# A duo's reciprocal in two halves, and its product after the next maxima are split

### Which function is being tuned?

```
# fourth: block-causal self attention
dots = einsum('bhqd,bhkd->bhqk', q, k) * scale;  dots = where(mask, dots, -inf)
attn = softmax(dots);  out = einsum('bhqk,bhkd->bhqd', attn, v)  @ w_out + b_out
# fifth: latent cross attention; the keys are the context and x together (154 + 512)
kv = concatenate([x, lat], axis=1) @ Wkv
attn = softmax(einsum('bhid,bhjd->bhij', q, k) * scale)
out = einsum('bhij,bhjd->bhid', attn, v)  @ Wout
```

### What was edited?

The reciprocal becomes two instructions of half the columns, with a piece of the next work between them. Unless it is the last duo of a pass, the second half stands behind the scores' maxima at 4.0 (latent) or 6.6 (causal) of the window, and POOL's product stands behind the splitting of the maxima at the end of that window; the eighth duo of a batch item has its product right after the second half.

```diff
             across_put(n, late_den, "den", st, n)
-            across_put(n, late_den + 0.01, "settle", st, n)
+            across_put(n, late_den + 0.01, "shares", st, n, 0)
+            if n + 1 < len(duos):
+                far = 2 * span + (4.01 if duos[min(n + 2, len(duos) - 1)][0] is latent else 6.61)
+                across_put(n, far, "shares", st, n, 1)
+                across_put(n, far + 0.01 if p == 7 else 3 * span - 0.05, "settle", st, n)
+            else:
+                across_put(n, late_den + 0.02, "shares", st, n, 1)
+                across_put(n, late_den + 0.03, "settle", st, n)
...
-                    def settle(n):
-                        if n >= 2:
-                            dve.wait_ge(duo_settled, n - 1)
-                        bk = drain(misc, ("den", n))
-                        dve.reciprocal(share[n % 2], bk[:, :]).then_inc(misc.free, 1)
+                    def shares(n, side):
+                        own = slice(2 * P * side, 2 * P * side + 2 * P)
+                        if side == 0:
+                            if n >= 2:
+                                dve.wait_ge(duo_settled, n - 1)
+                            drain(misc, ("den", n))
+                            dve.reciprocal(share[n % 2][:, own], misc.banks[0][:, own])
+                            return
+                        dve.reciprocal(share[n % 2][:, own], misc.banks[0][:, own]).then_inc(misc.free, 1)
```

More of the change, by code:

```diff
@@ L2112, in _ @@
                             duo_peaks(st, *k)
-                        elif what == "settle":
-                            settle(*k)
+                        elif what == "shares":
+                            shares(*k)
                         elif what == "end b":
```

### What did one profiled run look like?

How to read it: one execution, slowest core, us unless ns; L and a number is a source line. 1 busy time by engine, 2 the same in 40 slices (tenths; PEclk the granted TensorE clock), 3 DMA queues, 4 the chain that set the end, 5 groups by cost and what they waited for, 6 DMA issues and landing times. The chain is left out here.

```text
span 2244.1 us, 33158 instructions
## 1 busy us (share of the span) xinstructions
PE 1979.2 (88%) x12808; PEld 850.8 (38%) x12808; DVE 1290.1 (57%) x2673; ACT 885.0 (39%) x1492; POOL 855.2 (38%) x1130
## 2 busy tenths in 40 slices
PE   7988767899999998979889877678999999989798
PEld 2332445444433332325523324454444333323255
DVE  5654784466666546525546547844666665465254
ACT  2654433243434433422135544332434344334221
POOL 3420321144446665650023203211444466657500
PEclk8999888899999999989969998889999999999899
DMA  3000000100001000000030000001000010000000
GB/s 113 1 1 1 1 1 1 45 1 1 1 1 57 1 1 1 1 1 1 7 116 1 1 1 1 1 1 45 1 1 1 1 57 1 1 1 1 1 1 10
DMA packets 24401, 27.03 MB, mean 12 GB/s; under 512 B 2885, under 2 KB 20398, under 8 KB 23726
## 3 DMA queue, kind: packets, MB, share of 16 engines
q1 hardware_dynamic: 24238, 24.83, 3.5%
HBM read 23.77 MB, written 1.05 MB: 11 GB/s over the span
## 5 line engine op out<-in xcount | busy, mean ns | idle before, releaser
L1881 DVE TENSOR_REDUCE peaks<-psum 128x2 f32<-128x1024 f32 (+3 forms) x320 | 308.1, 972 | 271.0 <-PE psum L1312 185.7
L1537 ACT ACTIVATE arena<-psum 128x1024 f32<-128x1024 f32 (+2 forms) x288 | 281.1, 976 | 286.8 <-PE psum L1342 286.7
L1361 PE MATMUL psum<-arena,v_arena 128*64 128x512 f32 (+4 forms) x1280 | 300.0, 556 | 0.4
L1893 DVE RECIPROCAL hx<-psum 128x512 f32<-128x512 f32 x64 | 214.9, 3357 | 112.2 <-PE psum L1375 112.2
L2212 POOL TENSOR_TENSOR arena<-arena 128x512 f32<-128x512 f32 x192 | 239.4, 1268 | 60.0 <-ACT arena L1537 55.4
L1337 PE MATMUL psum<-qk 64*128 64x512 f16 (+4 forms) x1920 | 233.7, 349 | 14.9 <-DVE qk L1867 6.8
L2224 POOL TENSOR_TENSOR o_arena<-o_arena,hx 128x512 f32<-128x512 f32 x64 | 81.3, 1271 | 391.2 <-DVE hx L1893 391.2
L1312 PE MATMUL psum<-qk 64*128 64x512 f16 (+4 forms) x2304 | 209.8, 301 | 8.9 <-DVE qk L1871 7.9
L1826 DVE TENSOR_REDUCE peaks<-psum 128x4 f32<-128x616 f32 (+2 forms) x160 | 149.6, 946 | 98.6 <-PE psum L983 44.7
L2173 POOL TENSOR_SCALAR arena<-arena,rden 128x128 f32<-128x128 f32 (+1 forms) x160 | 84.5, 528 | 312.2 <-DVE rden L1919 312.0
L2147 POOL TENSOR_TENSOR rstd<-ve,neg_half 128x4 f32<-128x4 f32 x40 | 40.7, 1018 | 358.3 <-DVE ve L1737 351.3
(11 more groups left out here) (301 smaller groups left out, 3407.0 us busy)
## 6 DMA issues: line engine op xcount, KB each, us to landing
w_b<-in_w_e SPq DMA_DIRECT2D x4, 1024.0 KB, 7.0
w_b<-in_w_qkv SPq DMA_DIRECT2D x2, 1536.0 KB, 9.3
w_a<-in_w_kv SPq DMA_DIRECT2D x2, 1024.0 KB, 6.4
x_t<-in_x_t SPq DMA_DIRECT2D x4, 256.0 KB, 3.0
x<-in_x SPq DMA_DIRECT2D x4, 256.0 KB
w_a<-in_w_kvl SPq DMA_DIRECT2D x2, 512.0 KB, 4.5
w_b<-in_w_o SPq DMA_DIRECT2D x2, 512.0 KB, 10.5
w_a<-in_w_ql SPq DMA_DIRECT2D x2, 512.0 KB, 3.5
```

The lines of the kernel that those rows point to most:

```text
L1361: mm = pe.matmul(sums_bank[64 * h:64 * h + 64, q0:q1], v_wide[0:rows_, k, P * p + 64 * h:P * p + 64 * h + 64], dense[n % 2][0:rows_, h, at ...
L1537: act.activation(dense[n % 2][0:rows_, :, c0:c1], psum[0:rows_, at:at + 2, 0:c1 - c0], ACT.Exp).then_inc(duo_exp, 1)
L1881: ins = dve.tensor_reduce(dst, src, AXX, ALU.max, negate=True)
L1893: dve.reciprocal(share[n % 2], bk[:, :]).then_inc(misc.free, 1)
```

### What were the times without the change?

| | |
|---|---|
| time, median of 3 runs | 2240.5 us (2237.87 to 2257.58) |
| profiled execution: time, span | 2245.67 us, 2244.1 us |
| TensorE (PE) busy | 1979.2 us, 88% |
| VectorE (DVE) busy | 1290.1 us, 57% |
| ScalarE (ACT) busy | 885.0 us, 39% |
| GpSimd (POOL) busy | 855.2 us, 38% |
| VectorE's reciprocals, L1893 | 64 x 3357 ns = 214.9 us |
| POOL's products, L2224 | 64 x 1271 ns = 81.3 us, idle before them 391.2 us |
| TensorE's granted clock, mean | 0.936 |

### Did it help?

Slower: a run takes 1.1% more time than it did.

The changed kernel took 2271.14 us (median of 4 runs, 2265.55 to 2283.92), the kernel before 2245.35 us beside it: a ratio of 1.0108, 95% interval 1.0065 to 1.0151, about 24 us slower. The profiled execution took 2265.55 us with a span of 2264.0 us. The median lies outside the range of 2234 to 2263 us, on the side that was forecast.

A forecast was written before the change was run, and what follows sets the result against it. The prediction took TensorE as the limit where the change acts. From 2240.5 us it added 16 us for late denominators in latent duos and took off 5 us of gains: near 2251 us, range 2234 to 2263 us.

The forecast's parts named there:

- the side that was forecast: Whole kernel: slower, near 2251 us against 2240.5 us; within 1% 0.85, slower by over 1% 0.12.
- a loss of 0.8 us in each latent duo: POOL's chain in a latent duo ends near 958.7 us, so TensorE starts the denominators near 958.9, 0.8 us late.
- the loss returns in each latent duo: TensorE's later work shifts too: 12 latent duos x 2 passes x 0.8 = 19 us, taken as 13 to 19 us.
- maxima freed from a whole reciprocal: VectorE's maxima for TensorE's duo scores, no longer behind a 3.36 us reciprocal: next to nothing gained, TensorE idled 0.5 us.
- maxima split earlier: Gain from splitting the maxima earlier: one or two us more.
- 4 us were forecast in all: End of a pass: POOL no longer idles 5.94 us ahead of the last duo's additions; 2 us gained a pass.
- 16 us of loss less 5 us: Sum for the whole kernel: 2240.5 us plus the latent duos' loss, less the gains, near 2251 us.

### Why was the prediction wrong in size?

**The main cause.** The change puts POOL's product of 1.26 us between the splitting of the next maxima and the last item of additions, on the chain that the denominators' matmul waits for, and in the causal duos it makes that product wait for a late second half of the reciprocal. In the changed kernel that matmul waited for POOL in 26 duos of a pass, 0.35 us in a causal duo and mostly 0.80 us in a latent one. With the product moved behind the last additions, and nothing else changed, the causal waits went, 3 of 13 latent ones were left, and the time came back to 0.9979 of the kernel before (0.9938 to 1.0020), against 1.0108 (1.0065 to 1.0151) as changed. With only the two halves put back together, the product left where the change put it, the stretches from a pass's first to its last denominators' matmul (duo stretches below) became 12.8 us shorter in all, of the 24.9 us that the change had added.

**The latent duos: right in kind and per duo.** The prediction worked out a loss of 0.8 us in each latent duo from POOL's chain: fourth item bounded by its exponential, then splitting, product, last item. Measured were waits of 0.80 us, which made 0.88 us from one duo to the next, in nine duos of a pass: 15.8 us in two passes. The second duo of either batch item waited 1.6 and 1.5 us, 1.2 us longer each than before, which adds 4.9 us: 20.7 us, where 13 to 19 us were forecast (twelve duos were counted, and up to a third taken off). The Trainium skill, PSUM — Partial Sum Buffer, section Engine vs sequencer instructions, states that the queues of ScalarE, VectorE and GpSimd are strictly first in, first out. The trace agrees: the last item's exponential had ended at 968.25 us, and its additions started at 970.37 us, behind splitting and product.

**The step that failed: "the loss returns in each latent duo", with none for the causal ones.** The causal duos lost 10.24 us a pass, 20.5 us in all, more than the latent ones. Their product is bounded by the second half, which the change puts behind another piece of maxima: POOL stood 0.61 us for it, multiplied, and the last addition ended 0.35 us too late for the denominators. In 13 duos that makes 4.6 us of waits a pass. At the eighth duo the product follows the late half, and the output projection, which needs it, waited 2.8 us. Ahead of the fifteenth duo's denominators a coming duo's keys stood behind the half on VectorE, and TensorE waited 1.3 us. These waits are 8.7 us; a wait of 1.2 us for keys just ahead of that projection, in the kernel before, went. In all TensorE stood 7.0 us longer in a pass's causal duos and was busy 3.2 us longer. Right behind the output projection's wait the granted clock was 0.52 for 3.4 us (539.2 to 542.6 us), where it had been 1.00 all through the causal duos before. My estimate for that is 1.7 us: with the product moved behind the additions such a stretch was 6.8 us long in one pass and 3.4 us in the other, and TensorE's busy time there 193.7 and 192.0 us. The remaining 1.5 us weren't followed up. With both halves put back together, as early as the whole reciprocal was, the causal loss was 0.09 us a pass. The prediction asked of the late half only what it frees on VectorE, never who waits for its end.

**The gains.** It was said that maxima freed from a whole reciprocal bring next to nothing; TensorE had waited 0.5 us for them in the whole stretch, and that held. But another piece on VectorE stood behind the reciprocal: the add at the end of a batch item, for which TensorE waited 3.9 us a pass before, 0.7 us with the halves apart, and 3.9 us again with them together. That gain was missed. The one or two us that were forecast from maxima split earlier did not come: outside the end of the pass TensorE waited 1.1 us for split maxima before and after. At the end of a pass 4 us were forecast in all, from additions that no longer wait for the next to last reciprocal, less a product that comes behind the last: from the 30th to the last denominators' matmul the changed kernel made up 2.87 us a pass, 5.7 us in all. Behind that matmul the output projection then waited 6.1 us for the two products, in place of 4.9 us for one, which takes back up to 1.2 us a pass.

**The sum.** The forecast was 16 us of loss less 5 us, near 2251 us. In the duo stretches the causal duos lost 20.5 us and the latent ones, gains taken off, 4.5 us: 24.9 us. So 20.5 us were left out of the sum, and that alone took the time of 2271.14 us out of the range of 2234 to 2263 us. Two smaller terms partly cancel: the latent duos and the gains together cost 4.5 us where 11 us were forecast, and the kernel before took 2245.35 us beside the change, not the 2240.5 us that the sum starts from.

**Where the hoped for time went.** POOL's idle time before the product fell by 341.6 us, and little of that was on the path: at most the 2.87 us at the end of a pass. With the halves together and the product behind the last additions, so that neither loss was left, the kernel ran at 0.9991 of the time before (0.9956 to 1.0026). What that leaves in the duo stretches, 2.5 to 6.0 us a pass, is too small to be seen in whole runs.

### What carries over to other kernels?

When work is moved on an engine that isn't the bottleneck, ask which of its later pieces the bottleneck waits for next, and with how much slack: here that instruction started 0.37 us after the piece it waits for had ended, and a product of 1.26 us was put ahead of that piece. Do so for every kind of iteration, since in the causal duos the same product was bounded by another engine's late half. Work that nobody needs soon belongs behind the piece that somebody waits for.

### What did the runs show of the hardware?

Ahead of the first duo the granted clock can stay low with TensorE busy. A kernel with both halves of the reciprocal one right after the other was profiled twice. Its first profile had TensorE busy in 49.64 of 50 us from 50 to 100 us and a granted clock of 0.50, the lower level of 1.2 GHz; the kernel before had 0.96 there. The columns are the window, us, then busy us and instructions of TensorE, weight loads, VectorE, ScalarE and POOL, TensorE's granted clock, and DMA:

```profile
50.00:100.00 50.00, 49.64 (x298) 11.94 (x292) 20.95 (x28) 20.12 (x25) 13.80 (x37) 0.50 0.00 1
```

```profile
50.00:100.00 50.00, 46.90 (x439) 16.04 (x438) 32.05 (x50) 28.51 (x36) 19.52 (x50) 0.96 0.01 1
```

In both, a matmul at 31.9 and 31.7 us had waited 2.35 us for VectorE, and from 40 to 50 us both had a clock of 0.50 with 9.91 us busy; in the kernel before it then rose, in the other it didn't before 100 us. What made the difference no run shows. The first denominators' matmul came at 462.94 us against 444.54 us, some 18 us later, nearly as much as this change costs. In the second profile of the same kernel the clock from 50 to 100 us was 0.93, and that matmul came at 443.20 us. The Trainium skill, TensorE: Matmul & The Clock Gate, Part 1: The HAM clock gate, states that the default is throttled and activity releases it. These 50 us disagree: TensorE was busy in 49.64 of them and the clock stayed at 0.50.
